# Expert routing spread over more turns of a pipelined mixture of experts, with other places for its gate shares, tables and fetches

### Which function is being tuned?

```python
# layer 0, mixture: H = I = 256, E = 6, NS = 2 shared experts, C = 2 rounds
for j in range(C):
    residual = xf
    gate = xf @ router_W[j] + router_b[j]
    _, ids = jax.lax.top_k(gate + gate_bias[j], 2)
    sel = (ids[:, :, None] == jnp.arange(E)[None, None, :]).any(axis=1)
    weights = jax.nn.softmax(jnp.where(sel, gate, -jnp.inf), axis=-1)
    h = jnp.einsum('nh,ehi->eni', xf, exp_Wup) + exp_bup[:, None, :]
    h = jax.nn.silu(jnp.einsum('eni,eij->enj', h, exp_Wg) + exp_bg[:, None, :]) * h
    eo = jnp.einsum('eni,eih->enh', h, exp_Wdown) + exp_bdown[:, None, :]
    combined = jnp.einsum('ne,enh->nh', weights, eo)
    share_out = ...            # the same form, for two shared experts
    y = residual + combined + share_out
    xf = y * jax.lax.rsqrt(jnp.mean(y * y, axis=-1, keepdims=True) + EPS) * norm_w[j]
# layer 1, mixture: 8 experts, HIDDEN 512, same top 2, softmax of the two, gelu
gate_logits = tokens @ gate_w.T
gate_scores, expert_idx = jax.lax.top_k(gate_logits, 2)
...
```

### Which lines change?

- The picks of the two experts (`routed_vector`, once for each) are made in turn `NB - 2`, the first one ahead of that turn's other VectorE work, the second behind it; ranks follow in turn `NB - 1` and places in turn `NB`. The inversion stays in turns `NB + 1` to `NB + 4`.
- The softmax of the two gates (`gates_vector`, ScalarE's Exp, `shares_vector`) moves to turns `NB + 5` to `NB + 7`; in D it goes behind the dispatch.
- ScalarE writes its part of the inversion's table ahead of the turn's Silu.
- In round B1 the rows that come back have three buffers (`BACKS`) where they had two; mixing moves to the start of the turn, squaring to its end, weighing one turn ahead; the first weights are rounded before the first rows are weighed.
- In D the column numbers are no longer multiplied on GpSimd: of every 16 columns VectorE does 8 in one instruction, ScalarE the other 8 in one instruction each.

```diff
@@ -35,6 +35,8 @@
+TURN_COLS = 8
+BACKS = 3
@@ -66,7 +68,7 @@
...
 STEPS, LB, WM = 2 * NB + NBB, 2 + NBB, KD * D
 OUTS = STEPS - NB
-ROUTE_AT, COUNT_AT, INVERT_AT = NB - 1, NB, NB + 1
+ROUTE_AT, COUNT_AT, INVERT_AT, GATES_AT = NB - 2, NB - 1, NB + 1, NB + 5
 COLS = PICKS * NT
 DISP = {}
...
@@ -839,47 +841,55 @@
-def routing_vector(v, b, s, link, kind):
+def routed_vector(v, b, link, kind, which):
...
-    for pick, gate in ((one, ga), (two, gb)):
-        if pick is two:
+    pick, gate = ((one, b.r_ga[:, :]), (two, b.r_gb[:, :]))[which]
+    if which == 1:
...
+    v.tensor_reduce(top, z, AX.X, ALU.max).then_inc(link.sem, 1)
+    v.wait_ge(link.sem, link.next())
+    v.tensor_tensor(t, z, spread(top, E), ALU.is_equal).then_inc(link.sem, 1)
...
+    v.tensor_tensor(pick, t, spread(top, E), ALU.is_equal).then_inc(link.sem, 1)
+    v.wait_ge(link.sem, link.next())
+    v.tensor_tensor(t, pick, g, ALU.mult).then_inc(link.sem, 1)
+    v.wait_ge(link.sem, link.next())
+    v.tensor_reduce(gate, t, AX.X, ALU.add).then_inc(link.sem, 1)
+    v.wait_ge(link.sem, link.next())
+def gates_vector(v, b, s, link, kind):
+    top, ga, gb = b.r_top[:, :], b.r_ga[:, :], b.r_gb[:, :]
     v.tensor_tensor(top, ga, gb, ALU.max).then_inc(link.sem, 1)
...
     v.tensor_tensor(gb, gb, top, ALU.subtract).then_inc(s.gates[kind].sem, 1)
+def shares_vector(v, b, s, link, kind):
+    top, ga, gb = b.r_top[:, :], b.r_ga[:, :], b.r_gb[:, :]
     v.wait_ge(s.gate_exp[kind].sem, s.gate_exp[kind].at(0))
...
@@ -991,15 +1001,15 @@
...
         for par in range(2):
             sp.wait_ge(r.scattered[par].sem, r.scattered[par].at((NBB - 1 - par) // 2))
-        fetch_sync(sp, b, r, dram.kept[0], 0)
-        fetch_sync(sp, b, r, dram.kept[0], 1)
+        for t in range(BACKS):
+            fetch_sync(sp, b, r, dram.kept[0], t)
     for t in range(NB):
         sp.wait_ge(r.h.sem, r.h.at(t0 + t))
...
             sp.wait_ge(r.row_kept[t % 2].sem, r.row_kept[t % 2].at((t0 + t) // 2 - 1))
         sp.dma_start(rows_of(dram.rows[rnd], t), by_chunk(tile_of(b, t))).then_inc(r.row_kept[t % 2].sem, 16)
-        if rnd == 1 and t + 2 < NB:
-            fetch_sync(sp, b, r, dram.kept[0], t + 2)
+        if rnd == 1 and t + BACKS < NB:
+            fetch_sync(sp, b, r, dram.kept[0], t + BACKS)
     for par in range(2):
         sp.wait_ge(r.row_kept[par].sem, r.row_kept[par].at(rnd * (NB // 2) + NB // 2 - 1))
...
@@ -1032,10 +1042,10 @@
...
 def fetch_sync(sp, b, r, kept, t):
-    if t >= 2:
-        sp.wait_ge(r.ss.sem, r.ss.at(t - 2))
+    if t >= BACKS:
+        sp.wait_ge(r.ss.sem, r.ss.at(t - BACKS))
     for i in range(PICKS):
-        sp.dma_start(b.back[t % 2][:, i, :, :], kept[i * N + t * TB:i * N + (t + 1) * TB, :].rearrange("(c p) n -> p c n", p=P)).then_inc(r.fetched[t % 2].sem, 16)
+        sp.dma_start(b.back[t % BACKS][:, i, :, :], kept[i * N + t * TB:i * N + (t + 1) * TB, :].rearrange("(c p) n -> p c n", p=P)).then_inc(r.fetched[t % BACKS].sem, 16)
...
@@ -1253,19 +1263,23 @@
...
         act.activation(b.hot_id[:, :, 1, :], b.hot_at[:, :, :], ACT.Copy, scale=b.disp[:, DISP["p1"]]).then_inc(r.hot_part.sem, 1)
-    if rnd == 1:
-        weigh_scalar(act, b, r, 0, 0)
-        weigh_scalar(act, b, r, 0, 1)
-        square_scalar(act, b, r, 0, 0)
-        weigh_scalar(act, b, r, 0, 2)
-        square_scalar(act, b, r, 0, 1)
     for j, now, after, third in turn_steps(rnd):
         if now is None:
             gate_weights(after)
+            up_weights(after)
+            if rnd == 1:
+                weigh_scalar(act, b, r, 0, 0)
+                weigh_scalar(act, b, r, 0, 1)
+                square_scalar(act, b, r, 0, 0)
+                weigh_scalar(act, b, r, 0, 2)
+                square_scalar(act, b, r, 0, 1)
             taken(after)
-            up_weights(after)
-        if rnd == 1 and j + 3 < NB:
+            if rnd == 1:
+                weigh_scalar(act, b, r, 0, 3)
+        if rnd == 1 and j < 1:
             square_scalar(act, b, r, 0, j + 3)
+        if INVERT_AT <= j < INVERT_AT + 4:
+            hot_part(j - INVERT_AT)
         if third is not None and third.fresh:
             gate_weights(third)
...
@@ -1279,22 +1293,22 @@
...
             if after.fresh:
                 down_weights(after)
-        if rnd == 1 and j + 4 < NB:
-            weigh_scalar(act, b, r, 0, j + 4)
-        if j == ROUTE_AT:
+        if rnd == 1 and j >= 0 and j + 4 < NB:
+            square_scalar(act, b, r, 0, j + 4)
+        if rnd == 1 and j + 5 < NB:
+            weigh_scalar(act, b, r, 0, j + 5)
+        if j == GATES_AT + 1:
             routing_scalar(act, b, s, ("B0", "B1")[rnd])
-        if INVERT_AT <= j < INVERT_AT + 4:
-            hot_part(j - INVERT_AT)
 def back_of(b, group, t):
-    return b.close_back[t % CLOSE_BUFS] if group else b.back[t % 2]
+    return b.close_back[t % CLOSE_BUFS] if group else b.back[t % BACKS]
...
     back = back_of(b, group, t)
     if group == 0:
-        act.wait_ge(r.fetched[t % 2].sem, r.fetched[t % 2].at(t // 2))
+        act.wait_ge(r.fetched[t % BACKS].sem, r.fetched[t % BACKS].at(t // BACKS))
     else:
         act.wait_ge(r.closing[t].sem, r.closing[t].at(0))
...
@@ -1444,20 +1458,25 @@
...
         near(1)
         far(2)
-    else:
-        far(0)
-        far(1)
-        near(0)
-        far(2)
-        near(1)
     for j, now, after, third in turn_steps(rnd):
         if now is None:
             gate_weights(after)
+            up_weights(after)
+            if rnd == 1:
+                far(0)
+                far(1)
+                near(0)
+                far(2)
+                near(1)
             taken(after)
-            up_weights(after)
             logits(after)
         elif after is not None and after.kind == "new":
             logits(after)
+        if j == ROUTE_AT:
+            v.wait_ge(r.logits.sem, r.logits.at(rnd * NB + NB - 1))
+            routed_vector(v, b, link, ("B0", "B1")[rnd], 0)
+        if rnd == 1 and j >= 0:
+            far(j + 4)
         nearer(j + 3)
         if third is not None:
...
@@ -1465,6 +1484,8 @@
...
             if third.fresh:
                 up_weights(third)
+        if j == COUNT_AT + 1:
+            places_vector(v, b, link, r)
         if rnd == 0:
             near(j + 3)
...
@@ -1475,14 +1496,19 @@
...
         if rnd == 1:
             near(j + 3)
-        far(j + 4)
+        if rnd == 0 or j < 0:
+            far(j + 4)
         if j == ROUTE_AT:
-            routing_vector(v, b, s, link, ("B0", "B1")[rnd])
+            routed_vector(v, b, link, ("B0", "B1")[rnd], 1)
             picked_vector(v, b, link, r, rnd)
         if j == COUNT_AT:
             ranks_vector(v, b, link, r, rnd)
-            places_vector(v, b, link, r)
+        if j == COUNT_AT + 1:
             hot_vector(v, b, r, rnd, 0)
+        if j == GATES_AT:
+            gates_vector(v, b, s, link, ("B0", "B1")[rnd])
+        if j == GATES_AT + 2:
+            shares_vector(v, b, s, link, ("B0", "B1")[rnd])
         if INVERT_AT <= j < INVERT_AT + 4:
             inverted_vector(v, b, link, r, rnd, j - INVERT_AT)
...
@@ -2184,8 +2210,11 @@
...
     for j in range(4):
         cs = slice(j * COLS // 4, (j + 1) * COLS // 4)
+        mine = slice(cs.start, cs.start + TURN_COLS)
         v.tensor_tensor(b.hot_at[:, cs, :], mid(table("iotaq")[:, 0:nq], COLS // 4), spread(b.at_f[:, cs], nq), ALU.is_equal).then_inc(r.hot_at.sem, 1)
         v.tensor_tensor(b.hot_in[:, cs, :], mid(table("iota"), COLS // 4), spread(b.in_f[:, cs], P), ALU.is_equal).then_inc(r.hot_in.sem, 1)
+        v.wait_ge(r.hot_at.sem, r.hot_at.at(j))
+        v.tensor_tensor(b.hot_id[:, mine, 0, :], b.hot_at[:, mine, :], spread(table("turn")[:, mine], nq), ALU.mult).then_inc(r.hot_turn.sem, 1)
     v.wait_ge(r.inverse.sem, r.inverse.at(0))
     v.tensor_copy(b.found, b.bank[2][:, 0:2 * nq]).then_inc(link.sem, 1)
...
@@ -2218,14 +2247,9 @@
...
         cs = slice(j * COLS // 4, (j + 1) * COLS // 4)
         act.wait_ge(r.hot_at.sem, r.hot_at.at(j))
+        for col in range(cs.start + TURN_COLS, cs.stop):
+            act.activation(b.hot_id[:, col, 0, :], b.hot_at[:, col, :], ACT.Copy, scale=float(col))
         act.activation(b.hot_id[:, cs, 1, :], b.hot_at[:, cs, :], ACT.Copy, scale=b.disp[:, DISP["p1"]]).then_inc(r.hot_part.sem, 1)
-def dispatch_gpsimd(g, b, r, nblk):
-    for j in range(4):
-        cs = slice(j * COLS // 4, (j + 1) * COLS // 4)
-        g.wait_ge(r.hot_at.sem, r.hot_at.at(j))
-        g.tensor_tensor(b.hot_id[:, cs, 0, :], b.hot_at[:, cs, :], spread(b.disp[:, DISP["turn"]][:, cs], nblk * QBD), ALU.mult).then_inc(r.hot_turn.sem, 1)
...
@@ -2608,7 +2631,9 @@
...
             b.m_hi, b.m_lo = ([sb(sc, f"{n}{i}", [P, KD, BS], F32R) for i in range(2)] for n in ("m_hi", "m_lo"))
             with ExitStack() as over:
-                b.sent = [sb(over, f"sent{i}", [P, QB, D]) for i in range(2)]
+                b.sent_both = sb(over, "sent", [P, 2, QB, D])
```

(36 more changed lines are left out.)

### What does the profiler show before the change?

The page is one execution under the profiler, slowest core; times in us unless marked ns, Lnnn a source line. Parts: engine busy times, 40 slices in busy tenths (PEclk is TensorE's granted clock), DMA queues, the critical chain, the costliest instruction groups (busy, mean ns, idle before and its releaser), DMA issues.

```text
span 2277.1 us, 31646 instructions
## 1 busy us (share of the span) xinstructions
PE 1836.2 (81%) x11154; PEld 1599.2 (70%) x11154; DVE 1424.2 (63%) x2509; ACT 1047.9 (46%) x2062; POOL 928.1 (41%) x952
## 2 busy tenths in 40 slices
PE   3899999999889798888579779989378973599990
PEld 2788888888778687676567668768156773499990
DVE  3565555654338775555555856556588677388877
ACT  4244333443223334444344334434488652388882
POOL 0232223322111045566410246665356333588745
PEclk7999999999979999889878889989589975699995
DMA  5000000000131305555443125545610013388856
GB/s 194 1 1 10 9 9 9 0 9 9 44 126 56 109 19 156 146 160 150 139 129 112 45 65 169 167 151 135 223 42 1 1 47 111 111 263 276 263 169 230
DMA packets 145939, 231.61 MB, mean 102 GB/s; under 512 B 28050, under 2 KB 103060, under 8 KB 140820
## 3 DMA queue, kind: packets, MB, share of 16 engines
q1 hardware_dynamic: 122196, 165.47, 22.2%
q0 software_dynamic: 23616, 64.52, 9.8%
HBM read 174.07 MB, written 55.33 MB: 101 GB/s over the span
## 4 chain that ended last, share of the span: by engine, by line
PE 57%; issue 16%; DVE 13%; POOL 6%; ACT 5%; DMA 2%; another core or an unknown queue 1%; SPq 0%; POOLq 0%; DVEq 0%; ACTq 0%
PE bank L147 38%; PE bank L1108 3%; PE bank L1900 3%; PE bank L398 2%; PE bank L410 1%; POOL a_aTm L815 1%; PE bank L2123 1%; DVE d_back L2464 1%; PE bank L1117 1%; DVE x L2468 1%; PE bank L2115 1%; PE bank L2315 1%; POOL a_xa L800 1%; POOL a_rs L139 1%
## 5 line engine op out<-in xcount | busy, mean ns | idle before, releaser
L158 POOL TENSOR_TENSOR spare_g<-neg_half 128x1 f32<-128x1 f32 x96 | 26.6, 277 | 617.6 <-ACT a_sg L507 138.7
L147 PE MATMUL bank<-gT_hi,w_hi 128*128 128x512 f32 x592 | 258.1, 436 | 14.5 <-issue 12.2
L147 PE MATMUL bank<-gT_hi,w_lo 128*128 128x512 f32 x592 | 247.2, 418 | 9.4 <-issue 9.3
L147 PE MATMUL bank<-gT_lo,w_hi 128*128 128x512 f32 x592 | 247.0, 417 | 8.9 <-issue 8.5
L1608 POOL DMA_INDIRECT b_kept<-sent,b_scatter_i x168 | 175.4, 1044 | 133.2 <-DVE sent L1437 89.9
L1601 POOL DMA_INDIRECT got<-b_rows,b_gather_i x168 | 168.9, 1006 | 100.0 <-issue 48.5
L1408 DVE TENSOR_TENSOR gT_lo<-bank,gT_hi 128x512 fp32r<-128x512 f32 x148 | 97.5, 688 | 172.9 <-ACT gT_hi L1225 66.8
L1250 ACT ACTIVATE m_hi<-gs 128x512 fp32r<-128x512 f32 x116 | 73.0, 634 | 198.6 <-DVE gs L1415 78.5
L147 PEld LDWEIGHTS bank<-gT_hi,w_lo 128*128 128x128 f32 x592 | 119.4, 202 | 42.5 <-issue 13.8
L147 PEld LDWEIGHTS bank<-gT_hi,w_hi 128*128 128x128 f32 x592 | 120.4, 203 | 40.7 <-issue 16.2
L147 PEld LDWEIGHTS bank<-gT_lo,w_hi 128*128 128x128 f32 x592 | 120.6, 204 | 38.2 <-issue 15.5
(11 more groups left out here) (448 smaller groups left out, 5824.3 us busy)
## 6 DMA issues: line engine op xcount, KB each, us to landing
v_raw<-in_units SPq DMA_DIRECT2D x39, 1024.0 KB
w_raw<-in_units SPq DMA_DIRECT2D x92, 256.0 KB
w_raw<-b_folded SPq DMA_DIRECT2D x44, 256.0 KB
b_rows<-x SPq DMA_DIRECT2D x16, 512.0 KB, 2.9
got<-b_rows SPq DMA_DIRECT2D x16, 512.0 KB, 3.9
got<-b_kept SPq DMA_DIRECT2D x16, 512.0 KB, 5.6
close_back<-b_kept SPq DMA_DIRECT2D x16, 512.0 KB, 8.5
d_back<-d_kept SPq DMA_DIRECT2D x16, 512.0 KB, 5.2
```

What stands on the lines that cost most here:

```text
L147: ins = pe.matmul(out, a, b, start=first and n == 0, stop=last and n == of - 1)
```

### How long did it take before?

| | |
|---|---|
| median of three runs | 2277.47 us (2276.76 to 2279.7) |
| the profiled execution | 2278.91 us, its span 2277.1 us |
| granted TensorE clock over the span | 0.887 |
| TensorE matmul busy | 1836.2 us (81%) |
| VectorE / ScalarE / GpSimd busy | 1424.2 (63%) / 1047.9 (46%) / 928.1 us (41%) |
| 760 to 840 us (routing of B0): TensorE / VectorE busy, clock | 62.85 / 67.33 us, 0.91 |
| 1165 to 1222 us (new blocks of B1): TensorE / VectorE / ScalarE busy, clock | 46.92 / 36.06 / 31.19 us, 0.91 |
| 1248 to 1327 us (routing of B1): TensorE / VectorE busy, clock | 62.47 / 66.50 us, 0.87 |
| 1893 to 1950 us (routing of D): TensorE / VectorE / GpSimd busy, clock | 12.09 / 40.78 / 24.67 us, 0.50 |
| comparison of D (L2187), the first one / the three others | 1.46 / 3.45 us |
| TensorE's waits in D for the column numbers (L2228) | 23.2 us in all, 4 times |

### What was expected?

The prediction took TensorE's waits on VectorE's routing, the second round's loop and D's GpSimd products as the limits. Terms 26 - 2 + 15 + 6 + 7 = 52 us, less 7, gave 2232 us, range 2217 to 2252.

### What happened to the run time?

New time over old: 0.9722, so faster.

The changed kernel takes 2216.7 us (median of 10 runs, 2209.49 to 2222.81) against 2277.12 us (2272.06 to 2291.95) for the kernel before: ratio 0.9722, 95% interval 0.9699 to 0.9745. The forecast was 2232 us with a range that began at 2217.

What follows compares the result with a forecast made beforehand.

Steps and rivals of the forecast that it cites:

- the forecast of 45: Whole kernel: gains summed to 52 us, less 7 taken off, giving 2232 us; faster 0.94.
- The reading that VectorE's routing chains held TensorE: Two routed rounds: TensorE waits while VectorE forms the routing, about 16 us per round exposed.
- the table part: Routed rounds: ScalarE's 1.31 us leaves the path of each inversion; four give about 3 us more.
- The first term: Routed rounds: the same VectorE chains spread over three turns bring back 10 of the 16 us exposed per round.
- The Exp pair: Moved into a turn with room, it should cost at most 1 us of table loads each round.
- The 7 us taken off: Off the 52 us: less idle TensorE may get a clock below 0.91, and VectorE's waits are in program order.
- the loop: Second round's new blocks: mix, square, Silu, product, normalise make an 11.4 us turn; spanning several turns gains 15 us.
- the 8.9 forecast: Second round's new blocks: expected turn of 8.9 us instead of 11.4, with TensorE's own work some 8.3.
- The start of that round: Second round: third fetch buffer and earlier weight rounding shorten its start by about 6 us.
- D: 7 forecast: Last mixture: quarters and tail shorter with products off GpSimd, gate shares off the path with 2 us; 7 together.
- The estimate of 4.4 us for a quarter: Last mixture: a quarter shared between VectorE and ScalarE takes 4.4 us instead of 5.7, comparison 1.46 instead of 3.45.
- The way to slower: Second round: late fetches behind row stores grow turns to some 14 us; with Exp loads 2290 us; slower 0.03.

### Why the change gains 60 us, and why the forecast of 45 fell short

**The cause.** The kernel went from 2277 to 2217 us because waits of TensorE were taken out in four places, and because TensorE was granted its full clock more often where they had been; its work is the same. More than half, 32.8 us of the 60.1 between the two traces, lies in the two stretches where the experts are routed (from the ninth to the seventeenth block of a round, 98.8 and 99.5 us down to 82.4 and 83.1). Three parts of the change were each put back alone there. Picks, counts and places in two turns instead of three cost 6.9 and 6.2 us, of which 3.0 and 2.2 come back when only the two picks are made in one piece. ScalarE's part of the inversion's table, behind the rounding of the product instead of ahead of Silu, cost 6.1 and 6.4 us. The gate shares with their two Exp, back in the routing turns, cost 3.2 and 2.4 us. The three add up to 16.2 and 15.0 of the 16.4.

**The reading that VectorE's routing chains held TensorE was right, its sum too low.** The forecast gave 10 us a round to the spreading of the chains, 3 to the table part, and took off 1 for Exp: 12 of the 16.4. The first term is about right if the gate shares, which stood in the same chain, are counted with it: 6.9 + 3.2 us in the first round and 6.2 + 2.4 in the second. The term that was mis-sized is the table part ("four give about 3 more"): it is worth 6. In a turn in which an inversion is already under way it costs 0.6 to 1 us. At the first inversion it stands at the end of a chain that is late already, and there it costs 3.9 us in one turn (14.9 against 11.0 in the first round). Of the first round's 6.1 us 4.4 are waits; the other 1.75 are matmuls at a lower granted clock (0.96 in this stretch, 0.98 with the change), which the forecast did not price. The Exp pair, priced at 1 us, shows no cost where it went. In the first round ScalarE waits 3.8 us for its next input behind the two table loads. In the second round the loads hold up Silu, and VectorE waits 2.4 us for it, but TensorE does not wait there, and its turn takes 9.9 us, an undisturbed one 9.8. ScalarE in the first round:

```profile
838.65 1.28 ACT L906 ACT_TABLE_LOAD   x1
...
840.84 1.28 ACT L1251 ACT_TABLE_LOAD   x1
```

**The 7 us taken off, mainly for the clock, are the step that failed, in sign.** The forecast assumed that TensorE with less idle time might be granted a lower clock. In the stretches that the change filled, the granted clock rose from 0.93 and 0.90 to 0.98 and from 0.89 to 0.95, and with it the same matmuls took less: 82.97 us of busy time became 79.50 in the second routing stretch, 81.65 became 79.23 in the first and 66.72 became 61.23 over the new blocks, 11.4 us in all. These are part of the gains of the three stretches: of the 45.6 us there, some 34 are waits and 11.4 this busy time. (Over the whole span the busy time falls by 7 us, 1836.2 to 1829.0, since the second round's sorted blocks ran at 0.89 after 0.90.) The two levels, half clock (1.2 GHz) and full (2.4 GHz), stand side by side in the one long turn that is left in the new blocks: behind a wait of 2.8 us like products start 0.43 us apart, and later in the same turn's work 0.23. The Trainium skill, TensorE: Matmul & The Clock Gate, Part 1, says it in the same direction, "the default state is throttled, and activity releases the throttle"; the traces agree, with 0.98 where TensorE waits 3.2 us and 0.93 where it waited 17.1. Without the deduction the forecast's own sum, 52 us, gives 2225 us, inside its range. The 8.1 us from there to the 60.1 of the two traces are 8.8 more in the two routing stretches, 3.1 more at the start of the second round, 3.4 more around D and 1.3 ahead of the first routing, less 2.2 in the new blocks and 6.3 in the sorted blocks.

**The second round's new blocks: the loop was read rightly, the size a little high.** The forecast had 15 us from mixing first and squaring last. Measured are 12.8, and with the old order put back alone, three fetch buffers kept, the blocks take 76.5 us again (76.8 before, 64.0 with the change): it is the order, not the third buffer. Six turns came down to the 8.3 to 8.4 us that TensorE's own work needs, below the 8.9 forecast. One still takes 14.3 us, and with it the average is 9.1; the old average was 11.0, not the 11.4 read from one pair. The long turn is the last one in which the square still stands at the head, ahead of Silu: ScalarE waits 5.1 us in it for VectorE's mix.

**The start of that round: 6 forecast, 9.1 measured.** With the old order in the turns but three buffers and the early weight rounding kept, this stretch stays at 55.5 us (64.6 before), so these two make the gain. The two were not tried apart.

**D: 7 forecast, 5.5 seen inside the dispatch and about 2 from the gate shares ahead of it.** D's part alone on the kernel before gives 19.6 us from the first comparison to the copy of the inverse, where it was 25.1, and the ratio 0.9962 (0.9931 to 0.9993), which fits. The estimate of 4.4 us for a quarter came out as 4.3. The first quarter was already 3.7 us long and became 4.4; the gain is in the next two (1.35 us each) and behind the last comparison (3.5 us).

**The way to slower, each turn waiting for a late fetch and growing to 14 us, did not appear.** ScalarE waited 3.7 us for one fetch just ahead of the changed new blocks; over them it waits for returned rows only 0.6 us. The one turn of 14.3 us waits for the mix, not for a fetch.

**What stays open.** The second round's sorted blocks took 242.0 and 249.1 us in two traces of unchanged code and 251 to 260 us in the changed kernel and the five kernels made from it. They vary by themselves, but all six lie above both; how much the change gives back there, and by what, is not shown. Nor was it followed up why the way from the last sorted block to D's first comparison is 5.1 us shorter, where the moved gate shares explain some 2 and D's part alone gave 2.8.

### What carries over to other kernels?

Price an operation on a waiting chain at the place where the chain is latest, not in the steady turns: the same 1.3 us of ScalarE cost 0.6 us in one turn and 3.9 in another. When waits of TensorE are removed, look at how its clock stands in dense stretches and in those with gaps before deducting anything: here 34 us of waits went from three stretches, and 11 us of busy time with them. In a software pipeline, move work with slack (gate shares, table loads) into turns where the engines that form the chain are not full, and put first in the turn what other engines wait for (here the mix), and last what needs their results (here the square).

### What did the runs show of the hardware?

- VectorE's comparison next to GpSimd's product was, as far as the records go, not slowed but held up. Before, the comparison was recorded from 1916.84 us for 3.45 us; GpSimd's product was recorded from 1914.7 for 4.26 us, to 1918.96. From there to the comparison's end at 1920.28 are 1.3 us, about what it takes alone (1.37). VectorE's write of the other table, 2.20 us, is as long beside the product as without it. The product's record covers 2.1 us of that write. An estimate says that it stood still in them: in layer 0 the like product has 1344 elements in each partition and takes 4.42 us, here 1248 and 4.26, so 96 elements are 0.16 us and 1248 some 2.1, half of what is recorded. No product ran without such a write beside it, so this half is not shown directly. The Trainium skill, SBUF — State Buffer, Terms, calls the port pair that VectorE and GpSimd share an exclusive lock in which the loser fully blocks; the trace agrees in the comparison's 3.45 us, as far as its records on GpSimd can be trusted.
- In the sorted blocks TensorE has stretches in which single matmuls follow each other at 1.4 us with no cause in the profile, here of the changed kernel, in the chain of waits:

```profile
1286.19 1.03 issue
1287.23 0.37 PE bank L149
1287.60 1.04 issue
1288.64 0.37 PE bank L149
```

In all kernels here a turn early in the second round's sorted blocks is long, 20 to 26 us where the shortest take 9.3. That is more than most things that the change moved. The cause was not tried.
